# VectorE's order of work in a pipelined cross-attention kernel: two small subtractions moved behind score tiles, and one normalisation moved ahead of the residuals in the last batch

## The chip, the cores and the metric

The kernel runs on one core of a Trainium2 chip. Its work is spread by hand over five instruction streams: TensorE (PE, with its weight loads shown apart as PEld), VectorE (DVE), ScalarE (ACT), GpSimd (POOL) and SyncE (SP, which issues every DMA of the kernel). The metric is the device time of one execution, in microseconds (us). Two per cent is taken as the line between "same" and "faster" or "slower".

## The reference

For each of 8 batches: 256 rows of 320 numbers attend to 112 text keys and, in a second softmax with a mask from boxes, to 8 image keys; there are 20 heads of 16. Both results are added, projected, and the bias and the input are added.

```python
q = split_heads(x @ w_q); k = split_heads(text @ w_k); v = split_heads(text @ w_v)
out_text = merge_heads(softmax(q @ k.T / 4) @ v)
k_ip = split_heads(ip @ w_k_ip); v_ip = split_heads(ip @ w_v_ip)
out_ip = merge_heads(softmax(q @ k_ip.T / 4 + mask_ip) @ v_ip)   # 8 image keys
out = (out_text + out_ip) @ w_out + b_out + x
```

All is float32. The kernel gets that accuracy from matmuls on a faster format by splitting each operand into a high part (a rounded copy) and a low part (the difference to it), and multiplying high by high, high by low and low by high.

## The kernel before, in words

After a prologue (weights, keys of all batches, values) every engine runs `step(b, k)` for b = 0 to 7. Step b is a software pipeline over three batches:

- it finishes the attention of batch b: transposed text scores ("b tiles", PE line 529), their exponentials on ACT (line 832, 10 per batch), products with values (line 574) and sums (line 588);
- it makes the score tiles of batch b+1 ("a tiles", PE line 496, n = 0 to 9, in two PSUM banks in turn). DVE reads each: a maximum for the softmax shift (line 1053) and the image scores (line 1056), in `read_a`. PE may write tile n only when DVE has read tile n-2 (`a_free`);
- it projects the queries of batch b+2 at its start (`project_q`, PE line 424, into the two spare banks). ACT copies out the high part `q_h`, DVE subtracts to get the low part `q_l` (`low_q`, two subtractions, line 982). SP stores both to DRAM (line 304) and loads them back in another layout (`queries`, line 312).

`low_ip` (line 982, tile `pip`) does the same for the image probabilities of batch b, in two parts. Part 0 is waited for by the first value product of PE, both parts by `image_out`.

The order on each engine is fixed by the code; engines meet at semaphores. The places that matter here:

- PE, `step` (line 646 on): `both(p)` writes the next a tile and b tile p. After `both(6)` it waits for `ql_done` and then runs `image_out(b, 0)`, which overwrites a spare bank that `low_q` reads.
- SP, `step` (line 343 on), one queue, in this order: load of the transposed input of batch b+3 into `x_raw` (line 333), residual input, image values, stores of `q_h` and then of `q_l` (the latter waits for `ql_done`), six key loads (line 294), three query loads (line 312, which wait for both stores to land), four key loads, two loads of the softmax shifts (line 319), three query loads, two key loads, and the store of the output of batch b-1.
- PE's first b tile of the next step waits for the shift loads. ACT's copy of the input (`split_x`, lines 768 and 769) waits for the `x_raw` load of its own step and stands ahead of probabilities 4 to 9 in ACT's order; PE may write b tile p only when probability p-2 is out of its bank.

In step 7 there is no next batch, hence no a tile. DVE then adds the residuals of batch 6 (`add_residual`, line 1124) and normalises batch 7 (`normalise`, lines 1091, 1093 and 1099, once for each of three chunks).

Of the kernel before, what the change touches and what calls it, by code (L numbers as in the profile page):

```python
# [89 lines left out]
def build(nc, xT, x, ctxT, ctx_ipT, bbox, wq, wk, wv, wk_ip, wv_ip, w_out, b_out, consts, out):  # L90
    ctx = ExitStack()
    with ctx:
# [146 lines left out]
        def exists(b):  # L239

            return not isinstance(b, int) or 0 <= b < B
# [9 lines left out]
        def sums(b, k, c):  # L251
            return a_bank[c - 1][:, 0:S] if sums_apart(b, c) else oz_bank[(k + c) % 2][:, S:2 * S]
# [728 lines left out]
        def _(dve):  # L981
# [52 lines left out]
            def low_q(c, part):  # L1034
                dve.wait_ge(qh_done, 2 * c + part + 1)
                if part == 0:
                    sub(q_l[:, 0:2, :], spare[0][:].rearrange("p (m n) -> p m n", m=2), q_h[:, 0:2, :]).then_inc(ql_done, 1)
                else:
                    sub(q_l[:, 2, :], spare[1][:, 0:S], q_h[:, 2, :]).then_inc(ql_done, 1)
# [4 lines left out]
            def read_a(c, n):  # L1044

                t, g = n % QT, n // QT
                heads = slice(GROUP * g, GROUP * (g + 1))
                dve.wait_ge(a_ready, 2 * GROUPS * c + n + 1)
                if n == 0 and not (isinstance(c, int) and c == 0):
                    dve.wait_ge(shift_ready, c)  # L1050
                    dve.wait_ge(ipd_done, c)
                s = a_bank[n % 2][:, 0:GROUP * KEYS].rearrange("p (h n) -> p h n", h=GROUP)
                nc.vector.tensor_reduce(negmax[:, t, :, 2 * g:2 * g + 2].rearrange("p a q -> p q a"),  # L1053
                                        s[:, :, 0:TEXT].rearrange("p (q a) n -> p q a n", a=2), X, ALU.max,
                                        negate=True).then_inc(a_max, 1)
                nc.vector.tensor_tensor(ips[:, t, heads, :], s[:, :, TEXT:KEYS],  # L1056
                                        mask[:, t, c, :].unsqueeze(1).to_broadcast([P, GROUP, IP]),
                                        ALU.add).then_inc(a_used, 1)

            def image_max(c):  # L1060
                dve.wait_ge(a_used, 2 * GROUPS * (c + 1))
                nc.vector.tensor_reduce(ipm[:], ips[:], X, ALU.max).then_inc(ipm_done, 1)

            def low_shift(c):
                dve.wait_ge(sh_done, c + 1)
                if c:
                    dve.wait_ge(shift_in, 32 * c)
                sub(shift_l, max_bank[0:H, 0:S], shift_h).then_inc(sl_done, 1)

            def image_sum(c):  # L1070
                dve.wait_ge(ipe_done, c + 1)
                nc.vector.tensor_reduce(ipz[:], ipe[:], X, ALU.add).then_inc(ipz_done, 1)
                dve.wait_ge(ipz_done, c + 1)
                if not (isinstance(c, int) and c == 0):
                    dve.wait_ge(ipp_done, c)
                nc.vector.reciprocal(ipr[:], ipz[:]).then_inc(ipr_done, 1)

            def low_ip(b, k, part):
                dve.wait_ge(pih_done, 2 * b + part + 1)
                if part == 0:  # L1080
                    sub(pip[64:P, 2, :], ip_bank(b, k, 0)[0:64, 0:S], pip[0:64, 2, :]).then_inc(pil_done, 1)
                else:
                    sub(pip[64:P, 0:2, :], ip_bank(b, k, 1)[0:64, :].rearrange("p (m n) -> p m n", m=2),
                        pip[0:64, 0:2, :]).then_inc(pil_done, 1)

            def normalise(b, k, c):
                dve.wait_ge(seed_done, XC * b + c + 1)
                r, turn = XC * b + c, (k + c) % 2

                z = sums(b, k, c)  # L1090
                nc.vector.tensor_tensor(z, z, rz[:, turn, :], ALU.mult).then_inc(zr_done, 1)
                dve.wait_ge(zr_done, r + 1)
                nc.vector.scalar_tensor_tensor(rz[:, turn, :], z, -2.0, rz[:, turn, :],
                                               ALU.add, ALU.mult).then_inc(rz_done, 1)
                dve.wait_ge(rz_done, r + 1)
                if c == 0 and not (isinstance(b, int) and b == 0):
                    dve.wait_ge(on_done, XC * b)
                dve.wait_ge(oz_ready, r + 1)
                nc.vector.scalar_tensor_tensor(ot[:, c, :], oz_bank[turn][:, 0:S], -1.0, rz[:, turn, :],  # L1099
                                               ALU.mult, ALU.mult).then_inc(ot_done, 1)  # L1100

            def add_image(b, c):
                dve.wait_ge(ot_done, XC * b + c + 1)
                dve.wait_ge(oi_done, 2 * b + 1 + c // 2)
                nc.vector.tensor_tensor(on[:, c, :], ot[:, c, :], oi[:, c, :], ALU.add).then_inc(on_done, 1)

            def low_out(b, c):
                dve.wait_ge(onh_done, XC * b + c + 1)
                sub(on_l[:, c, :], on[:, c, :], on_h[:, c, :]).then_inc(onl_done, 1)

            def last_chunk_out(b):

                dve.wait_ge(onh_done, XC * (b + 1))
                if not (isinstance(b, int) and b == 0):
                    dve.wait_ge(out_ready, QT * b)
                sub(on_l[:, 2, :], on[:, 2, :], on_h[:, 2, :]).then_inc(onl_done, 1)

            def add_residual(b, t):
                dve.wait_ge(out_ready, QT * b + t + 1)
                if t == 0:  # L1120
                    dve.wait_ge(xb_done, b + 1)
                    if not (isinstance(b, int) and b == 0):
                        dve.wait_ge(y_stored, 16 * b)
                nc.vector.tensor_tensor(y[:, t, :], spare[t][:, 0:D], xb[:, t, :], ALU.add).then_inc(y_done, 1)  # L1124

            def step(b, k):
                c = b + 1
                reads = [n for n in range(2 * GROUPS) if exists(c)]

                def some_a(n):  # L1130
                    for _ in range(n):
                        if reads:
                            read_a(c, reads.pop(0))

                if not exists(c):
                    dve.wait_ge(on_done, XC * (b - 1) + 2)
                    add_image(b - 1, 2)
                some_a(2)
                low_ip(b, k, 0)
                some_a(1)  # L1140
                low_ip(b, k, 1)
                some_a(1)
                if exists(b + 2):
                    low_q(b + 2, 0)
                    low_q(b + 2, 1)
                some_a(1)
                if not exists(c):
                    dve.wait_ge(onl_done, XC * (b - 1) + 2)
                    last_chunk_out(b - 1)
                some_a(5)  # L1150
                if exists(c):
                    image_max(c)
                    low_shift(c)
                if exists(b - 1):
                    add_residual(b - 1, 0)
                    add_residual(b - 1, 1)
                normalise(b, k, 0)
                if exists(c):
                    image_sum(c)
                    normalise(b, k, 1)  # L1160
                    normalise(b, k, 2)
                else:

                    normalise(b, k, 1)
                    add_image(b, 0)
                    add_image(b, 1)
                    low_out(b, 0)
                    low_out(b, 1)
                    normalise(b, k, 2)
                    add_image(b, 2)  # L1170
# [22 lines left out]
            ones(0)  # L1193
            ones(1)
            every_step(dve, step)
            last_chunk_out(B - 1)
            add_residual(B - 1, 0)
# [148 lines left out]
```

## Time and profile before

| | |
|---|---|
| median of 3 runs | 215.69 us (215.29 to 219.06) |
| the profiled execution, whole | 215.45 us |
| its span | 213.7 us |
| busy: PE, DVE, ACT, POOL | 185.9, 147.3, 129.1, 107.0 us |
| PE weight loads | 152.0 us |
| chain that ended last, shares of the span | PE 53%, DVE 14%, SP's queue 10%, ACT 8%, DMA 5% |

How to read it: times of instructions count from the start of the span; about 1.8 us of the whole time lie outside it. A matmul's end is modelled, since matmuls are pipelined. A bracket behind a row, [0.41 <-DVE ips L1056], says how long the engine stood idle before that instruction, and which instruction's end released it; "issue" there means that nothing the profile shows was waited for.

### The profile page before, as it was taken

How to read it: one execution, taken by the hardware profiler on the slowest of the kernel's cores; microseconds unless marked ns; L12 is line 12 of the kernel's file. 1: busy time of each engine (PE TensorE's matmuls, PEld its weight loads, DVE VectorE, ACT ScalarE, POOL GpSimd, SP SyncE). 2: the span in 40 equal slices, each digit the busy share in tenths (PEclk: the TensorE clock that was granted, in tenths of full speed). 3: DMA queues.
4: the chain of work that ended last, by engine and by line, in shares of the span. 5: the costliest groups of instructions: out<-in, count | busy, mean ns of one | idle time of the engine just before them, and what ended most of it. 6: DMA issues, size and time to landing. Idle time of an engine off the chain costs nothing.

```text
span 213.7 us, 4700 instructions
## 1 busy us (share of the span) xinstructions
PE 185.9 (87%) x1608; PEld 152.0 (71%) x1608; DVE 147.3 (69%) x359; ACT 129.1 (60%) x298; POOL 107.0 (50%) x108
## 2 busy tenths in 40 slices
PE   0799799199999889999999999999999988998971
PEld 0689799099998666776958777695876756766751
DVE  1688423026565778788797888879778879788582
ACT  4367075002433985994796489479659747849640
POOL 7004039900147176774776568387558336647200
PEclk9999589959999999999999999999999999999998
DMA  3999825795597576387665768776574774220211
GB/s 99 340 399 389 287 53 170 178 262 123 167 240 261 184 178 152 93 263 161 179 218 161 167 202 255 155 223 203 160 160 135 230 161 134 61 72 0 80 46 61
DMA packets 36758, 37.73 MB, mean 177 GB/s; under 512 B 11520, under 2 KB 34944, under 8 KB 36736
## 3 DMA queue, kind: packets, MB, share of 16 engines
q1 hardware_dynamic: 36736, 37.44, 60.5%
q8 instruction: 13, 0.21, 0.4%
q14 instruction: 9, 0.07, 0.1%
HBM read 25.63 MB, written 11.47 MB: 174 GB/s over the span
## 4 chain that ended last, share of the span: by engine, by line
PE 53%; DVE 14%; SPq 10%; ACT 8%; issue 7%; DMA 5%; POOL 1%; DVEq 0%; POOLq 0%; ACTq 0%
PE bank L424 33%; SPq L294 6%; PE bank L496 5%; PE bank L574 5%; DVE negmax L1053 5%; PE bank L588 5%; ACT raw L832 4%; PE bank L529 3%; DMA box<-bbox 2%; SPq L312 2%; DMA x_raw<-xT 2%; DVE pip L982 2%; DMA qs<-shift 1%; DVE late L1124 1%; ACT late L850 1%
## 5 line engine op out<-in xcount | busy, mean ns | idle before, releaser
L1053 DVE TENSOR_REDUCE negmax<-bank 128x4 f32<-128x448 f32 x80 | 49.9, 624 | 26.6 <-PE bank L496 26.0
L832 ACT ACTIVATE raw<-bank 112x512 f32<-112x512 f32 x80 | 46.4, 599 | 2.9 <-PE bank L529 1.4
L1203 POOL TENSOR_TENSOR x_l<-x_raw,x_h 128x768 fp32r<-128x768 f32 x8 | 15.3, 1917 | 30.7 <-ACT x_h L769 30.7
L424 PE MATMUL bank<-ctx_hl,key_w 128*128 128x448 f32 x72 | 18.9, 428 | 6.5 <-DVE ctx_hl L982 6.5
L574 PE MATMUL bank<-raw,v 112*32 112x256 f32 x320 | 22.2, 385 | 1.2 <-DVE late L1099 0.4
L1254 POOL TENSOR_TENSOR late<-late 128x256 f32<-128x256 f32 x20 | 14.7, 734 | 17.0 <-DVE late L1099 17.0
L496 PE MATMUL bank<-ks,qs 96*128 96x240 f32 x80 | 16.5, 306 | 7.3 <-issue 5.1
L424 PEld LDWEIGHTS bank<-ctx_hl,key_w 128*128 128x128 f32 x72 | 16.2, 229 | 8.5 <-ACT ctx_hl L764 5.7
L588 PE MATMUL bank<-raw,con 112*32 112x256 f32 x320 | 22.1, 382 | 0.0
L424 PE MATMUL bank<-wo_h,ctx_hl 128*128 128x320 f32 x80 | 19.8, 317 | 2.4 <-DVE ctx_hl L982 2.4
L1203 POOL TENSOR_TENSOR ctx_hl<-late,ctx_hl 128x256 fp32r<-128x256 f32 x20 | 14.8, 738 | 14.2 <-ACT ctx_hl L859 10.5
L424 PE MATMUL bank<-x_l,wq_h 128*128 128x256 f32 x72 | 21.5, 310 | 0.0
L496 PEld LDWEIGHTS bank<-ks,qs 96*128 96x128 f32 x80 | 12.0, 195 | 11.6 <-issue 7.1
L874 ACT ACTIVATE log_z<-bank 128x256 f32<-128x256 f32 x24 | 9.2, 385 | 17.7 <-PE bank L588 17.6
L496 PE MATMUL bank<-key_w 96*128 96x240 f32 x80 | 17.0, 304 | 3.0 <-DVE ips L1056 1.4
L496 PEld LDWEIGHTS bank<-key_w 96*128 96x128 f32 x80 | 11.7, 188 | 8.8 <-DVE ips L1056 5.6
L801 ACT CAST q_h<-bank 128x512 fp32r<-128x512 f32 x8 | 4.7, 587 | 21.8 <-PE bank L424 21.8
L529 PE MATMUL bank<-qs,ks 100*112 100x256 f32 x80 | 16.0, 285 | 1.6 <-DMA qs<-shift 1.2
L424 PE MATMUL bank<-x_h,wq_h 128*128 128x256 f32 x48 | 15.7, 328 | 1.2 <-issue 1.2
L424 PEld LDWEIGHTS bank<-wo_h,ctx_hl 128*128 128x128 f32 x80 | 13.8, 188 | 3.3 <-issue 1.8
L424 PEld LDWEIGHTS bank<-x_l,wq_h 128*128 128x128 f32 x72 | 16.0, 222 | 0.0
L529 PE MATMUL bank<-key_w 100*112 100x256 f32 x80 | 15.5, 285 | 0.0
(104 smaller groups left out, 471.1 us busy)
## 6 DMA issues: line engine op xcount, KB each, us to landing
x_raw<-xT SPq DMA_DIRECT2D x8, 384.0 KB, 4.0
q_dram<-q_h SPq DMA_DIRECT2D x8, 384.0 KB, 3.5
q_dram<-q_l SPq DMA_DIRECT2D x8, 384.0 KB, 4.2
late<-x SPq DMA_DIRECT2D x8, 320.0 KB, 3.1
out<-late SPq DMA_DIRECT2D x8, 320.0 KB, 2.4
qs<-q_dram SPq DMA_DIRECT2D x12, 192.0 KB, 3.4
key_w<-q_dram SPq DMA_DIRECT2D x12, 192.0 KB, 3.4
qs<-q_dram SPq DMA_DIRECT2D x12, 128.0 KB, 2.8
```

Source lines behind the costliest of these rows:

```text
L294: sp.dma_start(ks[k][r:r + DH, pairs, ab, :].bitcast(F32), k_dram[blk % 2, pairs, ab, :, c, :].rearrange("p d n -> d p n")).then_inc(ks_in ...
L424: mm = pe.matmul(out_ap, lhsT, rhs, start=start and n == 0, stop=stop and n == len(products) - 1)
L496: mm = pe.matmul(a_bank[n % 2][:, 2 * KEYS * p:2 * KEYS * (p + 1)], qs[k][0:STACK, 2 * g + p, t * P:(t + 1) * P], ks[k][0:STACK, 2 * g + p ...
L529: mm = pe.matmul(banks[p % len(banks)][0:TEXT, S * ab:S * ab + S], ks[k][0:STACK + SHIFT, p, ab, 0:TEXT], qs[k][0:STACK + SHIFT, p, :], st ...
L574: mm = pe.matmul(oz_bank[(k + c) % 2][32 * j:32 * j + 32, 0:S], v[k][:, 2 * p + ab, :], probs[:, p, S * ab:S * ab + S], start=n < 4, stop= ...
L588: mm = pe.matmul(sums(b, k, c)[32 * j:32 * j + 32, :], con[0:TEXT, SUM_COLS + 32 * cols:SUM_COLS + 32 * cols + 32], probs[:, p, S * ab:S * ...
L801: copy(q_h[:, 0:2, :], spare[0][:].rearrange("p (m n) -> p m n", m=2)).then_inc(qh_done, 1)
L832: nc.scalar.activation(probs[:, p, :], b_banks(b)[p % len(b_banks(b))][0:TEXT, :], ACT.Exp, scale=SCALE).then_inc(p_done, 1)
L874: nc.scalar.activation(log_z[:, turn, :], sums(b, k, c), ACT.Ln).then_inc(log_done, 1)
L1053: nc.vector.tensor_reduce(negmax[:, t, :, 2 * g:2 * g + 2].rearrange("p a q -> p q a"), s[:, :, 0:TEXT].rearrange("p (q a) n -> p q a n", ...
L1203: sub = lambda o, a, b: nc.gpsimd.tensor_tensor(o, a, b, ALU.subtract)
L1254: nc.gpsimd.tensor_tensor(on[:, c, :], ot[:, c, :], oi[:, c, :], ALU.add).then_inc(on_done, 1)
```

## The change

In DVE's `step`, the second part of `low_ip` comes one a tile later (after tile 3 instead of tile 2), and both parts of `low_q` come two a tiles later (after tile 5 instead of tile 3). Two of the reads that stood behind them come ahead of them. In the last step `normalise(b, k, 0)` comes ahead of the two `add_residual` instead of behind them. No instruction is added or removed, and no other engine's code is touched.

```diff
                 some_a(2)
                 low_ip(b, k, 0)
-                some_a(1)
+                some_a(2)
                 low_ip(b, k, 1)
-                some_a(1)
+                some_a(2)
                 if exists(b + 2):
                     low_q(b + 2, 0)
                     low_q(b + 2, 1)
-                some_a(1)
                 if not exists(c):
                     dve.wait_ge(onl_done, XC * (b - 1) + 2)
                     last_chunk_out(b - 1)
-                some_a(5)
+                some_a(4)
                 if exists(c):
                     image_max(c)
                     low_shift(c)
+                if not exists(c):
+                    normalise(b, k, 0)
                 if exists(b - 1):
                     add_residual(b - 1, 0)
                     add_residual(b - 1, 1)
-                normalise(b, k, 0)
                 if exists(c):
+                    normalise(b, k, 0)
                     image_sum(c)
```

DVE in step 1, from the first part of the image probabilities on, as it was (bank0 and bank1 hold a tiles 2, 3, 4 and 5 in turn; bank6 and bank7 hold the projected queries):

```order
L982 TENSOR_TENSOR pip<-bank5,pip 64x256
L1053 TENSOR_REDUCE negmax<-bank0 128x2x2
L1056 TENSOR_TENSOR ips<-bank0,mask 128x32
L982 TENSOR_TENSOR pip<-bank4,pip 64x512
L1053 TENSOR_REDUCE negmax<-bank1 128x2x2
L1056 TENSOR_TENSOR ips<-bank1,mask 128x32
L982 TENSOR_TENSOR q_l<-bank6,q_h 128x512
L982 TENSOR_TENSOR q_l<-bank7,q_h 128x256
L1053 TENSOR_REDUCE negmax<-bank0 128x2x2
L1056 TENSOR_TENSOR ips<-bank0,mask 128x32
L1053 TENSOR_REDUCE negmax<-bank1 128x2x2
L1056 TENSOR_TENSOR ips<-bank1,mask 128x32
```

and the same place now:

```order
L982 TENSOR_TENSOR pip<-bank5,pip 64x256
L1053 TENSOR_REDUCE negmax<-bank0 128x2x2
L1056 TENSOR_TENSOR ips<-bank0,mask 128x32
L1053 TENSOR_REDUCE negmax<-bank1 128x2x2
L1056 TENSOR_TENSOR ips<-bank1,mask 128x32
L982 TENSOR_TENSOR pip<-bank4,pip 64x512
L1053 TENSOR_REDUCE negmax<-bank0 128x2x2
L1056 TENSOR_TENSOR ips<-bank0,mask 128x32
L1053 TENSOR_REDUCE negmax<-bank1 128x2x2
L1056 TENSOR_TENSOR ips<-bank1,mask 128x32
L982 TENSOR_TENSOR q_l<-bank6,q_h 128x512
L982 TENSOR_TENSOR q_l<-bank7,q_h 128x256
```

The tile that follows the first part of the image probabilities keeps its place. The second part moves behind one tile more, the low parts of q behind two. Steps 0 to 5 move in this way; step 6 has no low parts of q and moves the image probabilities alone.

DVE in the last step, from the low part of the last output chunk of batch 6 on, as it was (bank6 and bank7 hold batch 6's output, bank5 the sums of batch 7's first chunk):

```order
L982 TENSOR_TENSOR ctx_hl<-late,ctx_hl 128x256
L1124 TENSOR_TENSOR late<-bank6,xb 128x320
L1124 TENSOR_TENSOR late<-bank7,xb 128x320
L1091 TENSOR_TENSOR bank5<-bank5,late 128x256
L1093 SCALAR_TENSOR_TENSOR late<-bank5,late 128x256
L1099 SCALAR_TENSOR_TENSOR late<-bank5,late 128x256
```

and now:

```order
L982 TENSOR_TENSOR ctx_hl<-late,ctx_hl 128x256
L1091 TENSOR_TENSOR bank5<-bank5,late 128x256
L1093 SCALAR_TENSOR_TENSOR late<-bank5,late 128x256
L1099 SCALAR_TENSOR_TENSOR late<-bank5,late 128x256
L1124 TENSOR_TENSOR late<-bank6,xb 128x320
L1124 TENSOR_TENSOR late<-bank7,xb 128x320
```

The three instructions of the first normalisation have changed places with the two residual additions.

## Rows read from the trace of the kernel before

**Rows 1.** Windows, steps 1, 2, 3, 5: us; busy PE, PEld, DVE, ACT, POOL; clock; DMA; GB/s
```profile
86.30:104.66 18.36, 17.54 (x176) 13.81 (x175) 15.19 (x39) 13.46 (x34) 12.12 (x13) 1.00 0.64 175
104.66:123.04 18.38, 17.58 (x177) 13.85 (x175) 15.20 (x39) 13.48 (x34) 12.12 (x13) 1.00 0.69 188
123.04:141.66 18.62, 17.74 (x177) 13.87 (x175) 15.22 (x39) 13.46 (x34) 12.12 (x13) 1.00 0.72 201
...
160.03:176.71 16.68, 14.69 (x152) 10.88 (x150) 14.10 (x37) 12.00 (x30) 9.21 (x11) 1.00 0.63 176
```

**Rows 2.** Chain that ended last, step 5 into step 6: start us, us, what
```profile
174.07 2.60 DMA qs<-shift
176.71 0.50 PE bank L529 x2
```

**Rows 3.** Timeline, DVE, step 2: start us, us, instruction
```profile
107.92 0.68 DVE L982 TENSOR_TENSOR pip<-bank,pip 64x512 fp32r<-64x512 f32 x1
108.64 0.63 DVE L1053 TENSOR_REDUCE negmax<-bank 128x4 f32<-128x448 f32 x1
...
109.28 1.01 DVE L982 TENSOR_TENSOR q_l<-bank,q_h 128x512 fp32r<-128x512 f32 x2
...
110.83 0.62 DVE L1053 TENSOR_REDUCE negmax<-bank 128x4 f32<-128x448 f32 x1
```

**Rows 4.** Timeline, PE and its weight loads, step 2
```profile
107.94 0.30 PEld L496 LDWEIGHTS bank<-key_w 96*128 96x128 f32 x2 [0.69 <-DVE ips L1056]
...
109.60 0.30 PEld L496 LDWEIGHTS bank<-key_w 96*128 96x128 f32 x2 [0.41 <-DVE ips L1056]
...
111.26 0.30 PEld L496 LDWEIGHTS bank<-key_w 96*128 96x128 f32 x2 [0.41 <-issue]
...
111.71 0.19 PEld L424 LDWEIGHTS bank<-pip,vip_h 128*128 128x128 f32 x1
...
113.84 0.46 PE L496 MATMUL bank<-key_w 96*128 96x240 f32 x2 [0.20 <-ACT raw L832]
```

**Rows 5.** Timeline, SP's queue, step 2: the issues of DMAs
```profile
110.32 0.37 SPq L304 DMA_DIRECT2D q_dram<-q_l  x1
110.73 5.07 SPq L294 DMA_DIRECT2D ks<-k_dram  x6
...
123.49 0.41 SPq L333 DMA_DIRECT2D x_raw<-xT  x1
```

**Rows 6.** Timeline, SP's queue, step 0
```profile
73.62 0.37 SPq L304 DMA_DIRECT2D q_dram<-q_l  x1
75.00 2.69 SPq L294 DMA_DIRECT2D ks<-k_dram  x6
...
85.90 0.37 SPq L333 DMA_DIRECT2D x_raw<-xT  x1
```

**Rows 7.** Timeline, SP's queue, step 5
```profile
165.67 0.37 SPq L304 DMA_DIRECT2D q_dram<-q_l  x1
166.08 3.89 SPq L294 DMA_DIRECT2D key_w<-k_dram  x6
170.01 1.39 SPq L312 DMA_DIRECT2D key_w<-q_dram  x3
```

**Rows 8.** The tile q_l: issue of its store to landing, 8 stores
```profile
DMA to landing us min/median/max: 2.8/4.2/5.1
```

**Rows 9.** Timeline, ACT, the copies of the input in steps 1 and 3
```profile
90.03 0.61 ACT L768 CAST x_h<-x_raw 128x512 fp32r<-128x512 f32 x1
...
127.45 0.62 ACT L768 CAST x_h<-x_raw 128x512 fp32r<-128x512 f32 x1 [0.58 <-DMA x_raw<-xT]
```

**Rows 10.** Timeline, last step: ACT's seed of the first chunk, then DVE
```profile
198.75 0.42 ACT L876 ACTIVATE late<-log_z 128x256 f32<-128x256 f32 x1
...
199.90 0.49 DVE L1124 TENSOR_TENSOR late<-bank,xb 128x320 f32<-128x320 f32 x1 [1.53 <-PE bank L424]
...
203.22 0.43 DVE L1091 TENSOR_TENSOR bank<-bank,late 128x256 f32<-128x256 f32 x1 [0.16 <-ACT late L876]
```

## The prediction, made before the changed kernel was run

> **What bounds the kernel now.** I read the page first, for the engines: PE leads and no other engine is near it. Then I cut the span at the first b tile of each step and asked for busy time by window [rows 1]. Steps 1, 2 and 3 last 18.36, 18.38 and 18.62 us, and PE is busy for 17.5 to 17.7 of them at a granted clock of 1.00. So a step is PE's own work plus about 0.8 us of small gaps, and nothing that DVE does sooner can give back more than those gaps. Step 5 has no projection of queries, and lasts 16.68 us with PE busy for 14.69: here something else ends last.
>
> The chain of waits says what [rows 2]: the last shift load is issued at 174.07, lands 2.60 us later, and PE's first b tile of step 6 starts at 176.71. That load went through SP's queue behind everything that waits for the low part of q. In step 5 the queue runs from the store of `q_l` at 165.67 without a pause [rows 7]. It is just as tight before the input load: in step 3 ACT's copy of the input waited 0.58 us for it [rows 9], issued at 123.49 [rows 5], and in step 1 the load issued at 85.90 [rows 6] was used at 90.03 [rows 9] without a wait. The queue of SP, not DVE, is the second bound, and the change delays the instruction that starts it.
>
> **What the change gains in the steps: nothing.** PE names DVE at three weight loads [rows 4]. At 107.94 tile 4 waits for the read of tile 2, whose place has not moved. At 109.60 it idles 0.41 us "for DVE" before tile 5, but at 111.26, behind an equally long burst of sixteen small products, it idles the same 0.41 with nothing to wait for: that idle time belongs to the burst. Moreover DVE had read tile 3 by about 109.3 (108.64 plus the 0.64 to its next instruction [rows 3]). The third wait, before 113.84, ends with ACT. So the reads that come earlier release nothing. The other side of this is the third rival.
>
> **How late the low part of q becomes.** From the starts in [rows 3], a tile read costs 0.64 us, the second image subtraction 0.72, and `q_l` 1.01. Before, `q_l` ran from 109.28 to 110.29. Now: read of tile 3 from 107.92 to 108.56, image part to 109.28, read of tile 4 to 109.9. Tile 5 is not there yet: its weights load at 109.60 [rows 4] and a tile's two matmuls take about 0.5 (0.46 in the row at 113.84), so its read runs from 110.1 to 110.75 and `q_l` to about 111.8. That is 1.5 us later. PE asks for it at 111.71, at the weights of `image_out` [rows 4]: a new stall of about 0.2 us (0 to 0.4) in each of steps 1 to 5, which counts only where no larger delay of the same step covers it.
>
> **What SP makes of 1.5 us.** The store of `q_l` went out at 110.32, the key loads right behind it. The three query loads need both stores landed, and these take 2.8 to 5.1 us, median 4.2 [rows 8]. In step 5 the store was issued at 165.67 and the query loads at 170.01 [rows 7], 4.34 later: just its landing. If that stays, the whole queue slips by 1.5. But six key issues took 5.07 us in step 2 and 3.89 in step 5, against 2.69 in step 0 [rows 5 to 7]. I read the excess of 1.2 to 2.4 us as room that the queue lacks while the two stores, of `q_h` and right behind it of `q_l`, drain. Sent further apart, they should crowd it less. At worst nothing is absorbed (1.5 us late), at best all of it (0). The nearest row, step 5, has an excess of 1.2, and lands at 4.2 against a shortest of 2.8, so I take about half: 0.8 us late, with both ends kept.
>
> The Trainium skill, in "DMA: Bandwidth & Descriptors" (section "Anatomy of one DMA"), makes a transfer about 2.0 us of fixed cost plus its bytes at 436 GB/s. By that page, for 384 KB, my estimate is 2.9 us, and the trace's shortest of 2.8 agrees. By that page alone the store could absorb at most 1.3 of its 4.2 us; with all of it the sum below would end near 216.5 instead of 218.4.
>
> **The sum, as lateness of PE at the start of each step.**
> - Step 0: PE wrote b tile 5 by 75.00, when the key loads were released [rows 6]; a tile 5 was there about 0.3 earlier, its read would end at 75.35, `q_l` at 76.35, and after the 0.37 of the store the key loads start at 76.8 instead of 75.00: 1.8 late. There is no excess to absorb in 2.69. The input load goes from 85.90 to 87.7 and, with the 3.96 from issue to use in step 3 (123.49 to 127.45), ACT copies at 91.66 instead of 90.03: 1.6 late. ACT's delay reaches PE through the freeing of b tiles, where it already ends PE's wait at 113.84 [rows 4]. How much is covered shows in step 3: a wait of 0.58 made the step 0.25 longer than its neighbours, so 0.33 is covered. Step 2 starts 1.2 late (0.4 if a shorter landing helps; 2.3 if the queries wait for 76.4 + 4.2 = 80.6, 2.9 behind the 77.69 at which the keys ended).
> - Step 2: its input load is 0.8 late and its start 1.2 late, so no new wait; the 0.2 stall. Step 3 starts 1.4 late.
> - Step 3: the queue is 1.2 + 0.8 = 2.0 late, so the copy comes at 129.45. Without a wait it would come at 127.45 - 0.58 + 1.4 = 128.27. Of the 1.18, 0.33 is covered and 0.25 was there: +0.6 (0 to 1.3). Step 4 starts 2.0 late.
> - Step 4: the 0.2 stall. Step 5 starts 2.2 late.
> - Step 5: the shift loads already came last [rows 2], so their 0.8 (0 to 1.5) adds in full, covering the stall. Step 6 starts 3.0 late.
> - Step 6 moves only the second image part by one read, which PE needs no earlier than `image_out`: 0.
> - Step 7: the seed of the first chunk is ready at 199.17 and DVE stands idle until 199.90 [rows 10]. The three normalising instructions take 3 x 0.46, so they end at 200.6 and the first residual comes 0.7 late. The second waits for PE until 201.32 anyway, and PE asks only for both. The next normalisation starts at 203.22, released by ACT's seed, not by DVE (0.16 idle), so what is moved ahead shortens nothing: 0 (-0.2 to +0.2).
>
> Together 215.45 + 3.0 = 218.4 us. The sum stands on the profiled execution, 0.24 below the median of 215.69, and I leave that difference alone: it is within what this kernel repeats to.
>
> **Rivals.**
> 1. *Nothing is absorbed.* The queue slips by the full 1.5 each time. For it: the landing of 4.34 in step 5 explains the queries' start alone. Terms: 1.2 to 2.3, then 0.2, 1.3, 0.2 and 1.5, which is 4.4 to 5.5: 219.9 to 220.9 us.
> 2. *All is absorbed.* Key issues shrink to 2.7 and the landings to the short end. Then step 0 costs 0 to 0.4 and the stalls 0 to 0.2 each, four times: 215.4 to 216.7 us. For it: the excess of 2.4 in step 2. Against it: step 0 has no excess.
> 3. *It is faster.* If the 0.41 idle before tile 5 is really DVE's, the earlier read of tile 3 lets PE load weights during the burst. Seven steps x 0.41 is 2.9 us: 212.6 us, if the queue loses nothing; it decides as soon as that gain of 0.41 a step exceeds the queue's loss. The Trainium skill ("TensorE: Matmul & The Clock Gate", the section on how the array is built) says that PE's queue can pull weight loads ahead of matmuls in flight, which would work this way. Against it: the equal 0.41 at 111.26, where nothing was waited for.
>
> **How the numbers follow.** Forecast 0.43 (216.8 to 219.8), rival 1 0.24, rival 2 0.22, rival 3 0.11. About 2% is what tells a change here from none, so the lines lie at 220.0 and 211.4. Above 220.0 is most of rival 1: 0.19. Below 211.4 rival 3 would need more than its full price: 0.03. Within: 0.78. The range that leaves out rival 3 and the last of rival 1 and 2 is 215.4 to 221.0.
>
> **What would show it.** In the trace after: `q_l` in step 2 ends about 7.1 us after the step's first b tile (before 5.6); the store and all behind it in SP's queue later by 0.8 to 1.5 relative to the step; a wait of ACT for the input load of over 1 us in steps 1 and 3 and little in step 2, so steps of uneven length; PE's wait for the shift load at step 6 longer than before by 0.8 to 1.5 us; a short new wait of PE at `image_out`. The forecast is wrong if the weight load before tile 5 idles less than 0.41 and steps get shorter than 18.36, or if the queue's key issues shrink by as much as `q_l` is late.

## The result, and the profile after

The changed kernel is slower by about one per cent: ratio 1.0106 to the kernel before, 95% interval 1.0063 to 1.0149, which is 2.3 us (1.4 to 3.2) on 215.7. The forecast was +1.4% (218.4 on 215.45). The profiled execution took 217.72 us, its span is 215.9 against 213.7. The medians of all 20 runs (220.68 against 216.31) lie 2.0% apart; the ratio leaves out executions that took over 1.5% more than the fastest of their kernel, 13 of the changed kernel's 20 and 8 of the kernel before's, so it may leave out a part of the cost.

The page after shows where to look: PE is as busy as before (186.6 against 185.9 us), but the chain that ended last now runs more through SP's queue and DMA (46%) than through PE (28%). Before, PE had 53%, and SP's queue and DMA together 15%.

```profile
span 215.9 us, 4700 instructions
...
SPq 31%; PE 28%; DMA 15%; DVE 12%; issue 6%; ACT 5%; POOL 1%; DVEq 0%; POOLq 0%; ACTq 0%
```

Windows of the kernel after, cut at the first b tile of steps 1 to 7 (columns as in [rows 1], which has steps 1, 2, 3 and 5 of before):

```profile
84.89:103.70 18.81, 17.94 (x175) 13.93 (x175) 15.29 (x39) 13.62 (x34) 12.19 (x14) 1.00 0.63 171
103.70:123.08 19.38, 18.15 (x174) 14.03 (x175) 15.31 (x39) 13.25 (x33) 12.03 (x13) 1.00 0.71 192
123.08:142.05 18.97, 17.90 (x176) 13.93 (x175) 15.32 (x39) 13.44 (x34) 12.14 (x13) 1.00 0.71 194
142.05:160.43 18.38, 17.68 (x177) 13.87 (x175) 15.29 (x39) 13.43 (x34) 12.11 (x13) 1.00 0.67 185
160.43:178.32 17.89, 14.82 (x153) 10.95 (x151) 15.29 (x39) 11.98 (x30) 10.26 (x12) 1.00 0.63 170
178.32:194.80 16.48, 16.12 (x151) 12.22 (x151) 12.21 (x32) 11.24 (x27) 8.08 (x9) 0.90 0.24 77
194.80:215.90 21.10, 14.75 (x148) 10.72 (x144) 12.74 (x29) 11.54 (x28) 5.95 (x6) 0.94 0.14 47
```

| step | 0 | 1 | 2 | 3 | 4 | 5 | 6 | 7 to end | sum |
|---|---|---|---|---|---|---|---|---|---|
| before, us | 16.04 | 18.36 | 18.38 | 18.62 | 18.37 | 16.68 | 15.85 | 21.14 | 143.4 |
| after, us | 16.41 | 18.81 | 19.38 | 18.97 | 18.38 | 17.89 | 16.48 | 21.10 | 147.4 |
| difference | +0.37 | +0.45 | +1.00 | +0.35 | +0.01 | +1.21 | +0.63 | -0.04 | +4.0 |

The steps cost 4.0 us more in this pair of executions, but the one after reached step 0 1.8 us sooner (68.48 against 70.26), in code that the change does not touch: PE's clock in the prologue (44 to 50 us) was 0.83 against 0.61. What starts a run is not part of the change, and two single executions cannot give its size better than the ratio does. Nor is the cost only this lead being lost again: a kernel below with the same late low part of q started at 70.44 and took 126.3 us from step 0 to step 7, as this one did, against 122.3 before. The traces show the kinds of wait, waits for loads (up to step 5) and a slower clock (step 6). Which step a wait falls in changes from execution to execution: a kernel below whose code is that of before up to step 6 took 19.22 us for step 3, where ACT waited 1.18 us for its input load.

The low part of q, DVE in step 2 after, answers to [rows 3]:

```profile
108.40 0.63 DVE L1053 TENSOR_REDUCE negmax<-bank 128x4 f32<-128x448 f32 x1
...
109.27 0.62 DVE L1053 TENSOR_REDUCE negmax<-bank 128x4 f32<-128x448 f32 x1
...
109.91 1.01 DVE L982 TENSOR_TENSOR q_l<-bank,q_h 128x512 fp32r<-128x512 f32 x2
```

It ends at 110.92, 7.22 us after the step's first b tile at 103.70, against 5.63 before. The read at 109.27 starts late since tile 5 was just written. SP's queue from there, step 2 after, answers to [rows 5]; the three rows at the end are step 5, for [rows 7]:

```profile
110.95 0.37 SPq L304 DMA_DIRECT2D q_dram<-q_l  x1
111.36 3.02 SPq L294 DMA_DIRECT2D ks<-k_dram  x6
114.42 2.38 SPq L312 DMA_DIRECT2D qs<-q_dram  x3
...
123.57 0.41 SPq L333 DMA_DIRECT2D x_raw<-xT  x1
...
167.56 0.37 SPq L304 DMA_DIRECT2D q_dram<-q_l  x1
167.97 2.95 SPq L294 DMA_DIRECT2D key_w<-k_dram  x6
170.97 1.40 SPq L312 DMA_DIRECT2D key_w<-q_dram  x3
```

The six key issues now take 3.02 and 2.95 us, where they took 5.07 and 3.89. In step 2 a part of this goes back into the issues of the three query loads (2.38 instead of 1.39). That is no wait for a store: the store of `q_l` had landed 2.7 us after its issue, at 113.65, and the first query load began at 114.42, right behind the last key load. From the store to the end of these query loads it is 5.85 us in step 2 (6.92 before) and 4.81 in step 5 (5.73): of the 1.5 to 1.6 us about 1.0 is absorbed, and 0.5 to 0.6 goes through. Steps 3 and 4 absorb as much, but step 1 absorbs nothing (6.34 us after, 5.66 before).

The stores themselves changed too. The tile `q_l` after, from issue to landing, 8 stores, answers to [rows 8]:

```profile
DMA to landing us min/median/max: 2.7/2.9/4.8
```

With the two stores further apart the median fell from 4.2 to 2.9 us.

ACT's copies of the input in steps 2 and 3 show the wait for the input load, which was 0.29 and 0.58 us ([rows 9] has step 3) and is now 1.26 and 0.94. The first row is step 2 before, the other two are after:

```profile
108.79 0.62 ACT L768 CAST x_h<-x_raw 128x512 fp32r<-128x512 f32 x1 [0.29 <-DMA x_raw<-xT]
...
108.89 0.62 ACT L768 CAST x_h<-x_raw 128x512 fp32r<-128x512 f32 x1 [1.26 <-DMA x_raw<-xT]
127.85 0.62 ACT L768 CAST x_h<-x_raw 128x512 fp32r<-128x512 f32 x1 [0.94 <-DMA x_raw<-xT]
```

The chain that ended last, step 5 into 6, answers to [rows 2]. PE had idled 2.37 us before its first b tile of step 6, against 1.18 before the change:

```profile
174.29 0.69 SPq L319
175.03 3.25 DMA qs<-shift
178.32 0.72 PE bank L529 x4
```

The timeline of PE has the two waits, before the change and after it:

```profile
176.71 0.73 PE L529 MATMUL bank<-qs,ks 100*112 100x256 f32 x4 [1.18 <-DMA qs<-shift]
...
178.32 0.72 PE L529 MATMUL bank<-qs,ks 100*112 100x256 f32 x4 [2.37 <-DMA qs<-shift]
```

Only half of the 1.2 us is the queue's slip. The last shift load left 14.60 us into step 5 instead of 14.04, 0.56 later, and then took 3.25 us to land instead of 2.60, 0.65 longer.

What I had not forecast stands in short windows around this wait, whose clock column reads 1.00, 0.75, 0.50 and 0.85: PE idles, and then its clock falls to the lower of its two levels, 1.2 GHz instead of 2.4 (0.50 in the third row).

```profile
176.00:178.40 2.40, 0.08 (x1) 0.08 (x1) 2.15 (x6) 0.80 (x2) 2.11 (x3) 1.00 0.44 122
178.40:180.00 1.60, 1.60 (x11) 1.52 (x12) 0.70 (x3) 1.08 (x2) 0.00 (x0) 0.75 0.53 142
180.00:182.00 2.00, 2.00 (x12) 1.89 (x11) 1.70 (x6) 1.40 (x4) 0.08 (x1) 0.50 0.43 157
182.00:184.00 2.00, 1.98 (x23) 1.24 (x22) 1.82 (x6) 1.62 (x4) 2.00 (x3) 0.85 0.00 0
```

Last, PE's weight loads in step 2 after, for [rows 4]:

```profile
108.74 0.30 PEld L496 LDWEIGHTS bank<-key_w 96*128 96x128 f32 x2 [0.41 <-issue]
...
110.52 0.30 PEld L496 LDWEIGHTS bank<-key_w 96*128 96x128 f32 x2 [0.54 <-issue]
...
110.98 0.19 PEld L424 LDWEIGHTS bank<-pip,vip_h 128*128 128x128 f32 x1
```

The load of tile 5 still idles 0.41 us with its read long done; the name beside it has changed from DVE to "issue", the length has not.

### The profile page after: what moved, and what is told of

Read it like the earlier page. It is cut to its first block, busy times and chain, and to the rows that moved or that the text cites. A ratio compares the mean times of both kernels' runs of the same rounds, so it can differ in the third digit from the quotient of the medians.

```text
span 215.9 us, 4700 instructions
## 1 busy us (share of the span) xinstructions
PE 186.6 (86%) x1608; PEld 151.2 (70%) x1608; DVE 147.2 (68%) x359; ACT 129.3 (60%) x298; POOL 106.2 (49%) x108
## 4 chain that ended last, share of the span: by engine, by line
SPq 31%; PE 28%; DMA 15%; DVE 12%; issue 6%; ACT 5%; POOL 1%; DVEq 0%; POOLq 0%; ACTq 0%
SPq L294 14%; PE bank L424 10%; SPq L312 6%; PE bank L574 5%; PE bank L496 5%; DVE negmax L1053 4%; PE bank L529 4%; SPq L373 4%; DMA qs<-shift 4%; DMA q_dram<-q_l 4%; DMA raw<-wk_ip 3%; PE bank L588 3%; DMA x_raw<-xT 2%; SPq L319 2%; ACT raw L832 2%
## 5 line engine op out<-in xcount | busy, mean ns | idle before, releaser
L424 PE MATMUL bank<-ctx_hl,key_w 128*128 128x448 f32 x72 | 17.8, 410 | 6.3 <-DVE ctx_hl L982 6.3
L1204 POOL TENSOR_TENSOR ctx_hl<-late,ctx_hl 128x256 fp32r<-128x256 f32 x20 | 14.7, 736 | 17.0 <-ACT ctx_hl L859 12.5
L1255 POOL TENSOR_TENSOR late<-late 128x256 f32<-128x256 f32 x20 | 14.7, 732 | 17.1 <-DVE late L1099 17.1
L424 PEld LDWEIGHTS bank<-ctx_hl,key_w 128*128 128x128 f32 x72 | 15.3, 216 | 8.2 <-ACT ctx_hl L764 5.8
L424 PE MATMUL bank<-x_l,wq_h 128*128 128x256 f32 x72 | 20.8, 301 | 0.0
L496 PE MATMUL bank<-key_w 96*128 96x240 f32 x80 | 17.6, 313 | 2.8 <-ACT raw L832 1.0
L529 PE MATMUL bank<-qs,ks 100*112 100x256 f32 x80 | 16.6, 294 | 3.1 <-DMA qs<-shift 2.5
L496 PEld LDWEIGHTS bank<-key_w 96*128 96x128 f32 x80 | 12.2, 197 | 8.6 <-issue 4.8
L424 PE MATMUL bank<-x_h,wq_h 128*128 128x256 f32 x48 | 15.2, 318 | 1.2 <-issue 1.2
L424 PEld LDWEIGHTS bank<-x_l,wq_h 128*128 128x128 f32 x72 | 15.3, 212 | 0.0
```

Of the source, the lines that this page charges most:

```text
L424: mm = pe.matmul(out_ap, lhsT, rhs, start=start and n == 0, stop=stop and n == len(products) - 1)
L496: mm = pe.matmul(a_bank[n % 2][:, 2 * KEYS * p:2 * KEYS * (p + 1)], qs[k][0:STACK, 2 * g + p, t * P:(t + 1) * P], ks[k][0:STACK, 2 * g + p ...
L529: mm = pe.matmul(banks[p % len(banks)][0:TEXT, S * ab:S * ab + S], ks[k][0:STACK + SHIFT, p, ab, 0:TEXT], qs[k][0:STACK + SHIFT, p, :], st ...
L1204: sub = lambda o, a, b: nc.gpsimd.tensor_tensor(o, a, b, ALU.subtract)
L1255: nc.gpsimd.tensor_tensor(on[:, c, :], ot[:, c, :], oi[:, c, :], ALU.add).then_inc(on_done, 1)
```

## The experiments

Two theories stood against each other. **Queue**: the low part of q releases a store, and the loads that stand behind it end the waits of ACT and PE. **Engines**: the cost comes from DVE's order itself, through the image probabilities, the tiles or the tail. After the first results a third question came up, what the clock does in step 6. All ratios are to the kernel before on the same chip.

**Only the low parts of q.** The change's `low_q` behind tile 5, everything else as before:

```diff
                 low_ip(b, k, 1)
-                some_a(1)
+                some_a(3)
                 if exists(b + 2):
                     low_q(b + 2, 0)
                     low_q(b + 2, 1)
-                some_a(1)
...
-                some_a(5)
+                some_a(4)
```

> Only the low parts of q are taken two score tiles later; the image probabilities and the last batch keep their old order. Queue theory (a later low part of q delays SP's queue, and the loads behind it end PE's waits): all of the change's cost, a ratio of 1.008 to 1.015 to the kernel before, PE's wait for the shift loads at the start of step 6 over 2 us and, where it is that long, a granted clock of 0.5 behind it. Rival (the cost comes from the later low part of the image probabilities, or from the mere order of DVE's reads): 1.000 to 1.004.

Measured: 1.0125 (1.0017 to 1.0234), a wide interval. From step 0 (at 70.44, before: 70.26) to the end the profile has 147.5 us, as the whole change has 147.4, but it loses in other steps: 1.1 us in step 2, none in step 3, 0.8 in step 4. PE's wait at step 6 is 2.03 us, and step 6 lasts 16.77 us, 0.92 more than before, with a clock of 0.72 in its first 6 us. The low part of q alone makes the loss, as far as the interval can tell.

**Only the second image part.**

```diff
                 low_ip(b, k, 0)
-                some_a(1)
+                some_a(2)
                 low_ip(b, k, 1)
-                some_a(1)
                 if exists(b + 2):
```

> Only the second low part of the image probabilities moves, one score tile later; the low parts of q keep their place behind four tiles, and DVE does the same work ahead of them. Queue theory: the store of q_l goes out 5.6 to 5.7 us after the step's first b tile as before, and the ratio is 0.997 to 1.003. Rival (image probabilities): 1.005 or more. If the 0.41 us idle before the sixth tile's weights were DVE's, this kernel would be faster: 0.987.

Measured: 0.9965 (0.9916 to 1.0015). No cost, and no gain of 0.987: earlier reads alone do not shorten PE's steps (18.35 us where no load is waited for). This profile too has long steps with the low part of q in its old place: 18.87 us for step 4, where ACT waited 0.85 us for its input load, and 16.80 for step 6, at a lower clock after a wait of 1.59 us. So single traces of one queue order differ by up to 0.9 us in one step.

**Only the normalisation of the last batch.**

```diff
+                if not exists(c):
+                    normalise(b, k, 0)
                 if exists(b - 1):
                     add_residual(b - 1, 0)
                     add_residual(b - 1, 1)
-                normalise(b, k, 0)
                 if exists(c):
+                    normalise(b, k, 0)
                     image_sum(c)
```

> Only the first normalisation of the last batch goes ahead of the residuals. My prediction's term: 0 us, ratio 0.998 to 1.002, the tail from the first b tile of the last step to the end within 0.2 us of the 21.1 us of before. Rival (the tail gains because DVE's idle time is filled): 0.7 us shorter, ratio 0.997.

Measured: 0.9985 (0.9946 to 1.0023), 21.1 us from the first b tile of step 7 (at 194.22) to the end of the span (215.3). As forecast: nothing. In steps 0 to 5 this kernel's code is that of before, yet its trace has a wait in step 3 that is as long as those after the change: ACT stood idle for 1.18 us before its copy of the input at 129.09.

**The low parts of q earlier.**

```diff
                 some_a(1)
-                low_ip(b, k, 1)
-                some_a(1)
                 if exists(b + 2):
                     low_q(b + 2, 0)
                     low_q(b + 2, 1)
-                some_a(1)
+                low_ip(b, k, 1)
+                some_a(2)
```

> From the kernel before, the other way: the low parts of q are taken one instruction earlier, ahead of the second image part, after three tiles. q_l ends 0.7 us earlier. Queue theory: the whole queue moves up by 0.4 to 0.7 us where its store's landing sets it, PE's wait for the shift loads at step 6 falls from 1.2 to about 0.6 us, and ACT's waits for the input load vanish: 0.6 to 1.2 us faster, ratio 0.994 to 0.998. Rival (the queue is set by something other than q_l): 1.000 or more, since tile 3 is read 0.9 us later.

Measured: 1.023 (1.0156 to 1.0303), a clear miss: slower by 5 us. Its profile is of an execution of 230.1 us at a mean granted clock of 0.81, where the other five took 219.0 to 222.0, so I read no lengths of steps from it, only what waits for what. Its weight load for tile 5 in step 2 idles for DVE:

```profile
112.89 0.62 PEld L574 LDWEIGHTS bank<-raw,v 112*32 112x32 f32 x16
114.60 0.30 PEld L496 LDWEIGHTS bank<-key_w 96*128 96x128 f32 x2 [1.10 <-DVE ips L1056]
```

Here the wait is really DVE's, 1.10 us instead of 0.41: with `low_q` and the image part both ahead of tile 3's read, that read ends at 114.55 and PE goes on at 114.60. It is so in steps 1 to 5, which makes about 3.5 of the 5 us; where the rest goes this profile cannot say. And the store of `q_l` left 5.4 us after the step's first b tile instead of 5.7: SP had only just issued the store of `q_h`. The key loads behind it then waited until 6.5 us for PE's b tile 5, later than the 6.1 before. So there is nothing to gain on this side, and the reads do bind once 1.7 us of other work stand before tile 3. Of the orders tried so far, the engine theory is right in this one alone.

**The queue of SP re-ordered, with either order of DVE.** The same edit on the kernel before and on the changed one:

```diff
                     queries(b + 2, k, 0)
+                if exists(b + 1):
+                    shifts(b + 1, 1 - k)
+                if exists(b + 2):
                     sp.wait_ge(b_ready, PAIRS * (b + 1))
                     keys(b + 2, k, 0, 1)
                     keys(b + 2, k, 1, 1)
-                if exists(b + 1):
-                    shifts(b + 1, 1 - k)
+                if exists(b + 4):
+                    load_x(b + 4)
                 if exists(b + 2):
                     queries(b + 2, k, 1)
```

(and `load_x(b + 3)` no longer opens the step).

> DVE's order as in the kernel before; on SP's queue the two shift loads go right behind the first three query loads, and the input load right behind the shift loads, instead of near the end. Queue theory: the shift loads go out about 1.9 us earlier and PE no longer waits for them at step 6 (before: 1.2 us), ACT no longer waits for the input load, steps 1 to 4 all last 18.35 to 18.4 us: 1.2 to 2 us faster, ratio 0.990 to 0.995. Rival (the queue is not what ends these waits, memory bandwidth is): 0.998 or more.

> The full change with the same re-ordered queue. Queue theory: the late low part of q no longer reaches PE through the loads, only through the stall before the image output (0.2 us in steps 1 to 5): within 0.3 to 1 us of the other kernel with this queue, ratio to the kernel before 0.993 to 1.000. Rival (the change costs on PE or DVE themselves, the queue is only beside it): 1.006 or more.

Measured: 1.0003 (0.9967 to 1.0039) with the old order of DVE, 0.9967 (0.9930 to 1.0003) with the changed one. This is the pair that decides. The input and shift loads still stand behind the store of `q_l`, but further forward, and with that the same late low part of q (7.13 us into the step) costs nothing. Windows of the changed kernel with this queue, steps 1 to 3, 5 and 6:

```profile
86.15:104.53 18.38, 17.68 (x177) 13.89 (x175) 15.27 (x39) 13.43 (x34) 12.13 (x13) 1.00 0.66 182
104.53:122.89 18.36, 17.64 (x177) 13.86 (x176) 15.29 (x39) 13.45 (x34) 12.13 (x13) 1.00 0.74 200
122.89:141.26 18.37, 17.67 (x176) 13.87 (x175) 15.28 (x39) 13.42 (x34) 12.11 (x13) 1.00 0.72 205
...
159.62:176.51 16.89, 14.81 (x152) 10.95 (x150) 14.38 (x37) 11.97 (x30) 9.41 (x11) 1.00 0.62 175
176.51:192.28 15.77, 14.96 (x150) 11.00 (x150) 12.99 (x35) 10.96 (x27) 8.94 (x11) 1.00 0.30 90
```

Steps 1 to 3 all take PE's own 18.37, and ACT waits for no input load; only PE's wait for the shift loads at step 6 is left, 1.38 us. The expected gain of 1.2 to 2 us of the old order did not come. At step 6 PE waited only 0.61 us for its shift load, 0.57 less than before, but that step then lasted 16.41 instead of 15.85 us. DVE was still normalising batch 5 and read tile 0 only from 177.89 (177.79 before), and PE's third a tile waited for that read:

```profile
178.65 0.49 PE L497 MATMUL bank<-key_w 96*128 96x240 f32 x2 [0.51 <-DVE ips L1057]
```

Steps 5 and 6 together took 32.51 us, before 32.53. The wait that went had a second one behind it.

**Only the shift loads moved forward**, on the changed kernel (the first half of the edit above):

> The full change, with only the shift loads moved forward in the queue (behind the first three query loads); the input load stays at the end and goes out 0 to 0.1 us later. Queue theory: PE's wait of 2.4 us at step 6 and the low clock behind it go (about 1.2 + 0.6 us of the change's cost), ACT's waits for the input load in steps 2 and 3 stay (about 1 us): ratio 1.000 to 1.005. Rival (the input load is all that matters): 1.010, unchanged.

Measured: 1.0075 (1.0032 to 1.0117), a little above what I expected. The interval leaves out 1, so a part of the cost stays. PE's wait at step 6 fell from 2.37 to 1.14, the clock stayed at 1.00 and step 6 took 15.87 us. ACT still waited 0.92 us for its input in step 1, which lasted 18.95, and 0.46 in step 3. So by the traces both loads have a share. By the times that is not shown for the shift loads, since the interval overlaps the change's own (1.0063 to 1.0149).

**Shift loads on a queue of ACT's own**, beside the moved input load:

```diff
                 high_shift(c)
+                act.wait_ge(sh_done, c + 1)
+                nc.scalar.dma_start(qs[1 - k][STACK:STACK + 2, :, :].bitcast(F32),
+                                    shift_h.bitcast(F32)).then_inc(shift_in, 16)
                 image_exp(c)
+                act.wait_ge(sl_done, c + 1)
+                nc.scalar.dma_start(qs[1 - k][STACK + 2:STACK + 4, :, :].bitcast(F32),
+                                    shift_l.bitcast(F32)).then_inc(shift_in, 16)
```

> The full change, the input load moved forward in SP's queue (behind the first three query loads and four key loads), and the two shift loads issued by ACT on a queue of its own, the first right behind ACT's copy of the shifts, the second behind the image exponential. Queue theory: the shift loads leave about 172.0 us into the span instead of 174.3, do not stand behind SP's loads, and PE's wait at step 6 falls under 0.5 us; steps 1 to 4 last 18.36 to 18.4: 1.5 to 3 us faster than the kernel before, ratio 0.986 to 0.993. Rival (the loads land late because the memory system is busy, whatever queue they stand in): as with SP's queue re-ordered, 0.997.

> The same queues with DVE's order as in the kernel before. If, as I now think, the order of DVE's reads is itself worth nothing, the ratio is that of the run above within 0.003; the first change's idea (reads ahead) predicts this one slower by 0.005 or more.

Measured: 0.9997 (0.9961 to 1.0033) and 0.9999 (0.9956 to 1.0042). The two orders of DVE are again alike, but neither gains: the rival's number was right. That a busy memory system is the reason is argued from landing times, not shown. The chain of the changed order with this queue, step 5 into 6:

```profile
172.10 0.64 ACTq L916
172.88 4.49 DMA qs<-shift
177.42 0.72 PE bank L528 x4
```

The same place in the chain of the changed order with SP's queue re-ordered:

```profile
171.67 0.69 SPq L319
172.40 4.07 DMA qs<-shift
176.51 0.73 PE bank L530 x4
```

The second shift load was under way for 2.60 us before, 3.25 in the change, 4.07 when moved forward, and 4.49 on another queue. Counted from the store of `q_l` it lands after 11.0 us before (165.67 to 176.67), 10.7 in the change, 9.7 and 9.8 in these two. An earlier place buys at most 1.3 us, another queue nothing more.

**The low parts of q still later**, after tile 6 (from the kernel before, `some_a(4)` ahead of `low_q`, `some_a(3)` behind):

> From the kernel before: the low parts of q after tile 6 instead of tile 3, one tile later than in the change, the image probabilities in their old place. Tile 6 is written by PE only 1.65 us after tile 5, so q_l ends about 1.7 us later than in the change, 3.2 us later than before, and PE stalls at the image output. Queue theory: most of the further 1.7 us goes through to the loads, ratio 1.02 to 1.03 to the kernel before. Rival (the delay is absorbed by the room that the queue gains): 1.010 to 1.013, as with the change.

Measured: 1.0678 (1.0622 to 1.0734), 14.7 us, more than double of what I expected, and not through the loads: no copy of the input waited. Its profile is of an execution of 236.9 us, where the other six took 228.4 to 232.9. PE in step 2:

```profile
120.62 0.39 PE L424 MATMUL bank<-pip,vip_h 128*128 128x256 f32 x1 [1.51 <-DVE q_l L982]
```

PE stalls 1.5 us at the image output in each of steps 0 to 5, which is 9 us. Windows of step 2 around the stall, and step 4 as a whole:

```profile
119.10:120.60 1.50, 0.01 (x1) 0.00 (x0) 1.47 (x4) 0.75 (x2) 0.32 (x1) 1.00 0.41 139
120.60:122.00 1.40, 1.38 (x9) 1.38 (x10) 0.28 (x1) 0.59 (x1) 0.00 (x0) 0.77 0.35 121
122.00:124.00 2.00, 2.00 (x11) 2.00 (x11) 1.34 (x5) 1.45 (x3) 1.30 (x2) 0.50 0.76 196
...
154.22:174.22 20.00, 17.78 (x176) 13.85 (x175) 15.28 (x39) 13.53 (x34) 12.13 (x13) 1.00 0.56 155
```

In steps 1 to 3 the clock falls behind the stall, the clock column of each step reads 0.92, and they take 21.2 us instead of 18.4. Step 4 has the same stall, keeps 1.00 and takes 20.00. So 1.6 us a step are the stall and 1.2 go with the clock, in this execution. One more tile turns a late store into a stall of PE itself.

**PE kept busy in its wait at step 6**, on the changed kernel (the products are never used):

```diff
+                    if exists(c) and not exists(b + 2):
+                        pe.wait_ge(oi_done, 2 * b)
+                        pe.wait_ge(y_done, QT * (b - 1))
+                        for m in range(2):
+                            for n in range(8):
+                                pe.matmul(spare[0][:, S * m:S * m + S], wq_h[:, 0, 0:P], x_h[:, n % 2, :],
+                                          start=n == 0, stop=n == 7)
                     score_b(b, k, 0)
```

> The full change, and PE runs 16 matmuls whose result is never used (into a spare bank) before the first b tile of step 6, inside its wait for the shift loads, so that it does not stand idle there. Clock theory (the 0.6 us by which step 6 lasts longer than before, 16.48 against 15.85 us, come from a granted clock of 0.5 after 2.4 us of idle PE): clock 1.00 through step 6 and 15.9 us for it, 0.6 us faster than the change, ratio 1.007 to 1.009. Rival (step 6 is longer because of the later image part in DVE's order): clock 1.00 but step 6 still 16.4 us.

> The kernel of fill_after once more, for a second profile: clock theory says that the granted clock stays 1.00 through step 6 and step 6 lasts 15.7 to 15.9 us (change: 16.48 with the clock at 0.5 for a part of it).

Measured: 1.0112 (1.0051 to 1.0173), which does not tell 0.6 us from nothing. Step 6 is clear in both profiles, 15.75 us at a clock of 1.00 in the first and in the second:

```profile
182.26:197.99 15.73, 14.93 (x152) 10.98 (x151) 12.44 (x33) 10.97 (x27) 8.37 (x10) 1.00 0.27 87
```

With 2.15 us of filling work the clock stays at 1.00 and the step takes 15.73 us. The rival, DVE's order in step 6, would leave it at 16.4. Three kernels above with the same order of DVE and no filling work agree: where the clock stayed at 1.00, step 6 took 15.72 to 15.87 us. The 0.63 us of step 6 are the clock's.

No version beats the kernel before beyond its interval; the lowest ratios are 0.9965 (the image part alone) and 0.9967 (the change with SP's queue re-ordered).

## Why the prediction was right

Point by point, by its own steps:

- *DVE's earlier reads release nothing.* Right. The idle time of 0.41 us before tile 5 is unchanged, and moving a read alone gave 0.9965 with an interval that takes in 1. Rival 3 would have been 0.987, outside every interval.
- *`q_l` 1.5 us later.* Measured 1.6 in step 2, with its end 7.22 us into step 2 where I had 7.1.
- *A stall of 0.2 us at the image output in each of four or five steps.* Too large; its own times give 0.1 (111.8 against 111.71). In step 4, where nothing else is late, the image output began 7.18 us into the step against 7.14, and the step took 18.38 against 18.37. The two arrive within 0.1 us of each other, so the change stands at the very edge: one tile later costs 1.5 us a step.
- *The queue absorbs half, 0.7 of 1.5 us.* About 1.0 of 1.5 to 1.6 was absorbed in steps 2 to 5 and nothing in step 1. The key issues shrank to 3.0 us, as was argued. The landing of the store, which I put beside them, sets nothing: in step 5 before, the key issues ended at 169.97 (166.08 plus 3.89, [rows 7]) and the query loads began at 170.01, so the 4.34 were the issues, and that the landing took 4.1 was a coincidence. The limit of 1.3 us, which I had worked out from the landing, therefore bounds nothing here. The Trainium skill ("DMA: Bandwidth & Descriptors", "Anatomy of one DMA") gives its formula for transfers that GpSimd issues, and these are issued by SP; the estimate of 2.9 us still fits the stores once they are apart, which landed in 2.7 to 3.0 us in steps 0 to 5.
- *A sign of being wrong that came true.* I had called the forecast wrong if the key issues shrank by as much as `q_l` is late. In step 2 they shrank by 2.05 us, more than the 1.6. That is the condition of rival 2 (all is absorbed), and the landings were at the short end too. Its time did not follow, because the query issues took 1.0 us longer in that step and the loads behind them still came later. The sign was badly chosen.
- *Input loads make ACT wait, shift loads make PE wait.* Right in kind, and shown by moving these loads forward in the queue: 0.9967 instead of 1.0106. The places were not as forecast. I expected ACT to wait over 1 us in steps 1 and 3 and little in step 2; it waited nothing in step 1, 1.26 in step 2 and 0.94 in step 3. I put 1.2 us into step 1 and 0.6 into step 3; it was 0.8 in steps 0 and 1 together, 1.0 in step 2, 0.35 in step 3. I do not read more from the places, since they differ between executions.
- *+0.8 us at step 6.* Measured 1.2, and only 0.56 of it is the slip of the queue that the term stood for. The other 0.65 is the longer landing of the shift load, which I had left at 2.60; why it was longer is open.
- *Step 6: nothing.* Wrong. The longer wait brought the clock down and 0.6 us with it. I had read the clock as 1.00 in every step [rows 1] and not asked what a doubled wait would do to it.
- *The last step: nothing.* Right: -0.04 us in the pair, 0.9985 alone.

The sum was 3.0 and the measured 2.3 (1.4 to 3.2), while the one pair of traces shows 4.0 in the steps and 1.8 less before them. That the total came so near is in part luck, from errors that cancel: no stalls and a smaller slip of the queue on one side, a longer landing and a clock that I did not have on the other. The path (late store, late loads, waits of ACT and PE) is what the experiments bear out; its single terms are not.

## What to carry to other kernels

Before an instruction on an engine with time to spare is moved back, ask what it releases: here a store, and behind it in one queue thirteen loads, then the shift loads and the input load that others wait for. The slack of the instruction is that of the tightest load behind it, not that of its engine. And where a wait of TensorE grows, add what the clock does after it, and look for the second wait right behind the first before counting on its removal.

## What the runs showed of the hardware

- **A wait of PE can cost more than its length.** At the start of step 6, in single traces:

| kernel | PE idle, us | clock in the first 5.5 to 6 us of step 6 | step 6, us |
|---|---|---|---|
| queue re-ordered, old order | 0.61 | 1.00 | 16.41 |
| ACT's queue, old order | 0.92 | 1.00 | 16.05 |
| shift loads forward | 1.14 | 1.00 | 15.87 |
| before | 1.18 | 1.00 | 15.85 |
| normalisation only | 1.34 | 1.00 | 15.75 |
| queue re-ordered, changed | 1.38 | 1.00 | 15.77 |
| ACT's queue, changed | 1.50 | 1.00 | 15.72 |
| image part only | 1.59 | 0.71 | 16.80 |
| low parts of q still later | 1.96 | 0.50 | 20.67 |
| low parts of q only | 2.03 | 0.72 | 16.77 |
| the change | 2.37 | 0.70 | 16.48 |

  In the first row PE then waited for DVE instead. Leaving out the kernel of 20.67 us, whose whole execution was long, 0.6 to 1.1 us go with the lower level. The length of the wait alone does not decide: the stalls of 1.5 us in the kernel with the low parts of q still later brought the clock down in steps 1 to 3 and hardly in steps 4 and 5 (1.00 and 0.99). The Trainium skill ("TensorE: Matmul & The Clock Gate", "What's actually happening") describes such a gate that follows how busy PE has been; the rows and the run with filled idle time agree with it.
- **Two stores sent close together slow each other and the issues behind them.** With 0.6 us between the stores of `q_h` and `q_l` (steps 1 to 5 before) the second took 4.1 to 5.1 us to land and the six key loads 3.1 to 5.1 us to issue. With 2.1 to 2.5 us between them (steps 1 to 5 after) it was 2.7 to 3.0 and 3.0 us. The landing is as short in every kernel with the late store (median 2.7 to 3.0); the issues are not always, they took up to 4.2 us at the same distance (step 2 of the queue re-ordered, changed: 4.05).
- **An earlier issue is not an earlier landing by as much.** The second shift load of 20 KB took 2.60 us before and 4.49 when it was issued earliest behind the store, on a queue of its own. The DMA engines' mean share while it was under way was 0.42 in the first case and 0.79 in the second.
